# Fused attention and feed-forward stage: separate PSUM banks after attention, a shorter lag, another order

**Trace summary.** One profiled execution on the slowest core, in us unless ns is written; L12 is line 12 of the kernel. 1 busy time (PEld: TensorE's weight loads), 2 busy tenths in 40 slices (PEclk: granted clock), 3 DMA queues, 4 the chain that ended last, 5 costly groups with the idle time before them and its releaser, 6 DMA issues.

```text
span 1816.2 us, 50179 instructions
## 1 busy us (share of the span) xinstructions
PE 1585.6 (87%) x20035; PEld 1204.6 (66%) x20035; DVE 1185.0 (65%) x2955; ACT 991.7 (55%) x1855; POOL 696.2 (38%) x573
## 2 busy tenths in 40 slices
PE   5999999993999999679999999999999999996444
PEld 3777777772677777567777677777777777774222
DVE  5788888984211221276789888878888777776432
ACT  3777777751333333145566666665666665564222
POOL 2336666775000000276555444444444333331000
PEclk9999999985999999889999999999999999998555
DMA  9999910012444444210000000000000000000000
GB/s 294 400 387 379 373 60 25 31 32 83 131 148 148 148 148 148 68 39 27 19 18 18 17 23 19 20 23 20 19 21 21 14 11 14 11 11 7 6 6 12
DMA packets 86884, 154.25 MB, mean 85 GB/s; under 512 B 10448, under 2 KB 33104, under 8 KB 86416
## 3 DMA queue, kind: packets, MB, share of 16 engines
q1 hardware_dynamic: 74352, 123.85, 20.4%
q0 software_dynamic: 11312, 27.02, 4.5%
q10 hardware_dynamic: 1008, 0.40, 0.1%
HBM read 57.64 MB, written 93.59 MB: 83 GB/s over the span
## 4 chain that ended last, share of the span: by engine, by line
PE 28%; ACT 11%; DVE 10%; issue 9%; POOL 1%; ACTq 0%; DMA 0%; DVEq 0%; POOLq 0%
PE L1psY L1110 5%; PE L1psM L1159 4%; PE L1psT L1151 4%; PE L1psY L1117 4%; PE L1psS L1128 3%; ACT L1KT L1244 3%; DVE L1am L1507 2%; ACT L1qT L1300 2%; DVE L1sc L1453 2%; PE L1psY L1102 2%; PE L1psF L1174 2%; DVE L1top L1460 2%; ACT L1hs L1289 2%; ACT L1OT L1270 2%; PE L1psF L1181 1%
## 5 line engine op out<-in xcount | busy, mean ns | idle before, releaser
L1576 POOL TENSOR_TENSOR L1sc<-L1sc,L1rden 128x1024 f32<-128x1024 f32 x64 | 133.7, 2089 | 245.0 <-DVE L1rden L1469 244.9
L911 ACT ACTIVATE GhT<-GpsH,Gwx 128x512 f32<-128x512 f32 x156 | 107.2, 687 | 189.0 <-PE GpsH L887 188.5
L1571 POOL TENSOR_TENSOR L1sc<-L1sc,L1top 128x1024 f32<-128x1024 f32 x64 | 121.8, 1903 | 195.4 <-DVE L1top L1460 195.4
L788 POOL TENSOR_TENSOR L0sc<-L0sc,L0top 128x1024 f32<-128x1024 f32 x64 | 121.6, 1900 | 154.8 <-DVE L0top L546 154.7
L1110 PEld LDWEIGHTS L1psY<-L1xnT,L1WQ 128*128 128x128 f32 x1024 | 125.4, 193 | 79.3 <-ACT L1xnT L1239 74.9
L1110 PE MATMUL L1psY<-L1xnT,L1WQ 128*128 128x128 f32 x1024 | 149.4, 290 | 30.7 <-ACT L1xnT L1239 30.7
L1294 ACT ACTIVATE L1z<-L1psF,L1nround,L1scl 128x512 f32<-128x512 f32 x64 | 49.7, 777 | 231.4 <-DVE L1scl L1515 231.4
L927 DVE TENSOR_TENSOR Gyg<-GpsY,Gwx 128x512 f32<-128x512 f32 x39 | 27.0, 692 | 227.9 <-PE GpsY L894 227.9
L894 PEld LDWEIGHTS GpsY<-Gwx,GhT 128*128 128x128 f32 x1248 | 145.3, 192 | 17.7 <-issue 17.7
L1102 PE MATMUL L1psY<-L1cx,L1WK 128*128 128x128 f32 x1024 | 137.0, 278 | 10.3 <-DMA L1cx<-in_ctxT 10.3
L894 PE MATMUL GpsY<-Gwx,GhT 128*128 128x128 f32 x1248 | 145.6, 275 | 0.0
(11 more groups left out here) (233 smaller groups left out, 3757.6 us busy)
## 6 DMA issues: line engine op xcount, KB each, us to landing
rows_in<-L0zero SPq DMA_DIRECT2D x1, 34560.0 KB, 95.6
rows_out<-L0zero SPq DMA_DIRECT2D x1, 34560.0 KB
Gwx<-in_experts SPq DMA_DIRECT2D x39, 579.0 KB, 4.2
Gxg<-rows_in SPq DMA_DIRECT2D x39, 256.0 KB, 4.3
rows_out<-Gyg POOLq DMA_DIRECT2D x39, 256.0 KB, 4.3
L1cx<-in_ctxT SPq DMA_DIRECT2D x64, 64.0 KB, 1.8
out<-X SPq DMA_DIRECT2D x64, 64.0 KB, 1.7
L0ctxT<-in_ctxT SPq DMA_DIRECT2D x1, 2560.0 KB, 19.4
```

Of the source, the lines that this page charges most:

```text
L788: nc.gpsimd.tensor_tensor(sc[:, t % 4, :, :], sc[:, t % 4, :, :], top[:, t % 2, :].unsqueeze(2).broadcast_to([P, H, S]), ALU.subtract).the ...
L1571: nc.gpsimd.tensor_tensor(sc[:, t % SR, :, :], sc[:, t % SR, :, :], broad(top[:, t % 2, :]), ALU.subtract).then_inc(s["shifted"], 1)
L1576: nc.gpsimd.tensor_tensor(sc[:, t % SR, :, :], sc[:, t % SR, :, :], broad(rden[:, t % 2, :]), ALU.mult).then_inc(s["probs_ready"], 1)
```

**Timings so far.**

| | us |
|---|---|
| time, median of 3 runs | 1818.35 (1818.03 to 1822.97) |
| the profiled execution, its own time | 1817.86 |
| its span | 1816.2 |
| TensorE (PE) busy | 1585.6 (87%) |
| VectorE (DVE) busy | 1185.0 (65%) |
| ScalarE (ACT) busy | 991.7 (55%) |
| GpSimd (POOL) busy | 696.2 (38%) |

**Task.**

```python
# layer 1, attention: 16 heads of 64, keys and values from ctx_1024
fq = (q @ w_q).reshape(batch, seq_q, HEADS, ATTN).transpose(0, 2, 1, 3)
fk = (k @ w_k).reshape(batch, seq_k, HEADS, ATTN).transpose(0, 2, 1, 3)
fv = (v @ w_v).reshape(batch, seq_k, HEADS, ATTN).transpose(0, 2, 1, 3)
f = jnp.einsum('bhqd,bhkd->bhqk', fq, fk) / jnp.sqrt(jnp.float32(ATTN))
f = f + jnp.where(mask == 0, jnp.float32(-1000000000.0), jnp.float32(0.0))
ps = jax.nn.softmax(f, axis=-1)
attns = jnp.einsum('bhqk,bhkd->bhqd', ps, fv)
...
return attns @ out_w.T + out_b

# layer 1, feed-forward: quantised products around a convolution of width 3
h = bit_linear(x, w1)
h = depthwise_conv1d(h.transpose(0, 2, 1), conv_w, conv_b)
h = h.transpose(0, 2, 1)
h = jax.nn.silu(h)
return bit_linear(h, w2)

# the last two of four residual steps
x = x + jnp.tanh(g_xattn[1]) * _L1_xattn_ref(_layernorm(x, axis=-1), ctx_1024, ctx_1024, ...)
x = x + jnp.tanh(g_ffn[1]) * _L1_ffn_ref(_layernorm(x, axis=-1), ...)
```

**Change tried.** Once attention has ended (step LAST = 67 on) each kind of feed-forward piece has a bank of its own among those that attention held, and hidden blocks alternate between two. In these steps the last product (project) comes at the end of TensorE's list. The lags of the feed-forward are three steps shorter (13 to 20 steps become 10 to 17), and its preparation on VectorE is spread nine operations a step over three steps instead of five over five. TensorE turns the normalised x between the two halves of the probabilities, and does both halves of v before the feed-forward's last product; ScalarE follows the first of these. VectorE adds attention's output to x at the end of the step in which it is made rather than at the start of the next. Four tiles' rows instead of eight are gathered before the first step, and up to step 5 further gathers are issued behind GpSimd's normalisation.

```diff
--- before.py
+++ after.py
@@ -1038,11 +1038,11 @@
         rows_in = [sem(f"rows_in{w}") for w in range(YR)]
 
 
-        NORMS = [(0, 2), (2, 4), (4, 8), (8, 12), (12, 16)] + [(i, i + 8) for i in range(16, NT, 8)]
-        FIRST_FETCHES = 8
+        NORMS = [(0, 2), (2, 4), (4, 6), (6, 8), (8, 12), (12, 16)] + [(i, i + 8) for i in range(16, NT, 8)]
+        FIRST_FETCHES = 4
         collects = {}
         for t in range(2, NT):
-            k = 0 if t < 4 else 1 if t < 8 else max(2 + (t - 8) // 2, t - 13)
+            k = 0 if t < 4 else max(1 + (t - 4) // 2, t - 13)
             collects.setdefault(k, []).append(t)
         fetches = {}
         for k, ts in collects.items():
@@ -1050,12 +1050,23 @@
 
 
         LN, LX, LV, LT, LO = 0, 1, 2, 3, 4
-        FN, FX, FH, FT, FB = 8, 13, 14, 19, 20
+        FN, FX, FH, FT, FB = 7, 10, 11, 16, 17
+        LAST = NT + LT
         STEPS = NT + FB
         NORM_OPS, FFN_OPS = 17, 25
 
         def chunk(t):
             return next(c for c, (lo, hi) in enumerate(NORMS) if lo <= t < hi)
+
+        def bank(stage, t):
+
+            k = t + {"xq": FX, "hidden": FH, "turn": FT, "back": FB}[stage]
+            if k < LAST:
+                return "F", psF
+            if stage == "hidden":
+                return (("F", psF), ("T1", psT[:, 1, :, :].rearrange("p i f -> p (i f)")))[k % 2]
+            return {"xq": ("Y1", psY[:, 1, :]), "turn": ("T0", psT[:, 0, :, :].rearrange("p i f -> p (i f)")),
+                    "back": ("Y0", psY[:, 0, :])}[stage]
 
         def tile(k, lag):
             return k - lag if 0 <= k - lag < NT else None
@@ -1081,7 +1092,8 @@
         @block.tensor
         def _(pe):
             mm = nc.tensor.matmul
-            freed = {"M": None, "F": None}
+            freed = {"M": None, "F": None, "T0": (s["OT_ready"], 2 * NT), "T1": (s["OT_ready"], 2 * NT),
+                     "Y0": (s["v_ready"], 2 * NT), "Y1": (s["v_ready"], 2 * NT)}
 
             def take_bank(bank, sem, value):
                 if freed[bank]:
@@ -1162,30 +1174,34 @@
 
             def turn_xq(g):
                 pe.wait_ge(s["xq_ready"], g + 1)
-                take_bank("F", s["xqT_ready"], g + 1)
+                name, ps = bank("xq", G4 * g)
+                take_bank(name, s["xqT_ready"], g + 1)
                 for i in range(G4):
-                    last = nc.tensor.transpose(psF[:, i * P:(i + 1) * P], xq[:, g % 2, i, :], ident[:])
+                    last = nc.tensor.transpose(ps[:, i * P:(i + 1) * P], xq[:, g % 2, i, :], ident[:])
                 last.then_inc(s["x_ps"], 1)
 
             def hidden(n):
                 g, m = n // FM, n % FM
                 pe.wait_ge(s["xqT_ready"], g + 1)
-                take_bank("F", s["conv"], n + 1)
-                mm(psF[:], W1[:, m * P:(m + 1) * P], xqT[:, g % 2, :], start=True, stop=True).then_inc(s["h_ps"], 1)
+                name, ps = bank("hidden", n)
+                take_bank(name, s["conv"], n + 1)
+                mm(ps[:, :], W1[:, m * P:(m + 1) * P], xqT[:, g % 2, :], start=True, stop=True).then_inc(s["h_ps"], 1)
 
             def turn_h(t):
                 g, i = t // G4, t % G4
                 pe.wait_ge(s["hs_ready"], FM * (g + 1))
-                take_bank("F", s["z_out"], t + 1)
+                name, ps = bank("turn", t)
+                take_bank(name, s["z_out"], t + 1)
                 for m in range(FM):
-                    last = nc.tensor.transpose(psF[:, m * P:(m + 1) * P], hs[:, g % 2, m, i * P:(i + 1) * P], ident[:])
+                    last = nc.tensor.transpose(ps[:, m * P:(m + 1) * P], hs[:, g % 2, m, i * P:(i + 1) * P], ident[:])
                 last.then_inc(s["t_ps"], 1)
 
             def turn_back(t):
                 pe.wait_ge(s["z_out"], t + 1)
-                take_bank("F", s["q_out"], t + 1)
+                name, ps = bank("back", t)
+                take_bank(name, s["q_out"], t + 1)
                 for m in range(FM):
-                    last = nc.tensor.transpose(psF[:, m * P:(m + 1) * P], z[:, t % 2, m, :], ident[:])
+                    last = nc.tensor.transpose(ps[:, m * P:(m + 1) * P], z[:, t % 2, m, :], ident[:])
                 last.then_inc(s["b_ps"], 1)
 
             def project(t):
@@ -1202,10 +1218,12 @@
                     project_k(tx, 0)
                 if tt is not None:
                     turn_probs(tt, 0)
+                if tx is not None:
+                    turn_x(tx)
+                if tt is not None:
                     turn_probs(tt, 1)
                 if tx is not None:
                     project_k(tx, 1)
-                    turn_x(tx)
                 if n is not None:
                     hidden(n)
                 if tx is not None:
@@ -1218,10 +1236,9 @@
                     turn_back(tb)
                 if tv is not None:
                     project_v(tv, 0)
-                if tb is not None:
+                    project_v(tv, 1)
+                if tb is not None and k < LAST:
                     project(tb)
-                if tv is not None:
-                    project_v(tv, 1)
                 if tx is not None:
                     scores(tx)
                 if k >= FX and (k - FX) % G4 == 0 and k - FX < NT:
@@ -1230,6 +1247,8 @@
                     project_out(tt)
                 if th is not None:
                     turn_h(th)
+                if tb is not None and k >= LAST:
+                    project(tb)
 
         @block.scalar
         def _(act):
@@ -1272,14 +1291,14 @@
             def take_xqT(g):
                 act.wait_ge(s["x_ps"], g + 1)
                 wait(act, s["h_ps"], FM * (g - 1))
-                nc.scalar.activation(xqT[:, g % 2, :], psF[:], ACT.Copy).then_inc(s["xqT_ready"], 1)
+                nc.scalar.activation(xqT[:, g % 2, :], bank("xq", G4 * g)[1][:, :], ACT.Copy).then_inc(s["xqT_ready"], 1)
 
             def centre(n):
 
                 m = n % FM
                 act.wait_ge(s["h_ps"], n + 1)
                 wait(act, s["hs_ready"], n - FM + 1)
-                nc.scalar.activation(hc[:, m, :], psF[:], ACT.Identity, bias=cb[:, m:m + 1],
+                nc.scalar.activation(hc[:, m, :], bank("hidden", n)[1][:, :], ACT.Identity, bias=cb[:, m:m + 1],
                                      scale=taps[:, m, 1:2]).then_inc(s["c_act"], 1)
 
             def tanh(n):
@@ -1291,13 +1310,13 @@
             def rounding(t):
                 act.wait_ge(s["scl_ready"], t + 1)
                 wait(act, s["b_ps"], t - 1)
-                nc.scalar.activation(z[:, t % 2, :, :].rearrange("q m f -> q (m f)"), psF[:], ACT.Identity, bias=nround[:, 0:1],
+                nc.scalar.activation(z[:, t % 2, :, :].rearrange("q m f -> q (m f)"), bank("turn", t)[1][:, :], ACT.Identity, bias=nround[:, 0:1],
                                      scale=scl2[:, t:t + 1]).then_inc(s["z_out"], 1)
 
             def take_z(t):
                 act.wait_ge(s["b_ps"], t + 1)
                 wait(act, s["o_ps"], t - 1)
-                nc.scalar.activation(qT[:, t % 2, :, :].rearrange("f m q -> f (m q)"), psF[:], ACT.Identity,
+                nc.scalar.activation(qT[:, t % 2, :, :].rearrange("f m q -> f (m q)"), bank("back", t)[1][:, :], ACT.Identity,
                                      bias=nround[:, 1:2]).then_inc(s["q_out"], 1)
 
             act.wait_ge(s["consts"], 1)
@@ -1308,10 +1327,12 @@
                     take_k(tx, 0)
                 if tt is not None:
                     take_probs(tt, 0)
+                if tx is not None:
+                    take_xnT(tx)
+                if tt is not None:
                     take_probs(tt, 1)
                 if tx is not None:
                     take_k(tx, 1)
-                    take_xnT(tx)
                 if n is not None:
                     centre(n)
                 if tv is not None:
@@ -1438,8 +1459,10 @@
                         if (i - jobs[0]) * 5 // len(jobs) == j:
                             norm1(c, i)
                 for g in range(NG):
-                    if 0 <= k - (G4 * g + FN) < 5:
-                        ffn_in(g, 5 * (k - (G4 * g + FN)) + j)
+                    first = 9 * (k - (G4 * g + FN))
+                    for i in range(max(first, 0), min(first + 9, FFN_OPS)):
+                        if (i - first) * 5 // 9 == j:
+                            ffn_in(g, i)
 
             def layernorm(t):
                 dve.wait_ge(s["norm1_step"], done1[chunk(t)])
@@ -1481,7 +1504,7 @@
 
                 m = n % FM
                 dve.wait_ge(s["c_act"], n + 1)
-                h = psF[:].rearrange("f (b i) -> f b i", i=S)
+                h = bank("hidden", n)[1][:, :].rearrange("f (b i) -> f b i", i=S)
                 c = hc[:, m, :].rearrange("f (b i) -> f b i", i=S)
                 vec.scalar_tensor_tensor(c[:, :, 1:S], h[:, :, 0:S - 1], taps[:, m, 0:1], c[:, :, 1:S], ALU.mult,
                                          ALU.add).then_inc(s["c_1"], 1)
@@ -1504,7 +1527,7 @@
 
             def largest(t):
```

(26 more changed lines are left out.)

**Effect.** The kernel now needs 6.0% less time.

The kernel after takes 1708.5 us, median of 8 runs (1703.3 to 1711.74), the kernel before 1817.6 us, median of 8 (1814.99 to 1822.97). The ratio is 0.9396, 95% interval 0.9382 to 0.9411: 109 us less. The profiled execution took 1707.02 us, its span is 1705.4.

The account below looks back on a forecast made before the run. TensorE was taken to bound the attention steps, and a serial loop through bank F the steps after. Terms -67 + 9 - 25 - 3 = -86, cut to -78 for hand-overs, gave 1740 us, range 1715 to 1768.

Parts of the forecast that it names:

- The main cause: Steps after attention: all feed-forward pieces take bank F in turn, a serial 9.97 us loop; with own banks the pieces overlap.
- the late part: About 17 feed-forward-only steps after attention, about 142 us, become 14 steps and 75 us: 67 us less.
- The denser spreading of VectorE's preparation: Attention steps: nine small VectorE operations a step instead of five may bring new waits to an engine 77% busy.
- the new order's 0.8 us a step: Attention steps: TensorE's waits for xnT and qT can go; a good half counted, 25 us less in 56 steps.
- a loss in hand-overs: Whole kernel: some of the summed gain of 86 us will be lost in hand-overs, so 78 us is forecast.
- The new loop: Late steps with a hidden block: z to z over ScalarE and VectorE with own banks, about 5.3 us a step.
- The last group's preparation: Late part: the last group's VectorE work, which the long loop used to hide, adds about 7 us.
- The six steps without a hidden block: Late part with own banks: two turnings, maximum, scale and rounding, about 4.3 us a step, 26 us in all.
- More clock helps little: Late steps: TensorE should be granted more clock, which helps little, as the loop is elsewhere; no size given.
- three tiles' feed-forward: Moves from the late part into attention steps, where TensorE is the limit: about 3 us each, 9 us back.
- The strongest way to be slower: Denser VectorE jobs delay taps holding bank F; attention steps grow over 1.1 us, 60 us or more: 1825 us; slower 0.03.
- The start: Start of the fused stage: fewer gathers ahead save perhaps 3 us.

**Why the prediction had the cause and the direction, and too small a gain.**

The forecast was 1740 us, 1715 to 1768; the kernel takes 1708.5 where the kernel before takes 1817.6, below the range.

**The main cause: right.** In the kernel before all feed-forward pieces passed one PSUM bank in turn, and once attention had ended this made a step 9.97 us. With banks of their own a step is 4.62 us. Given to the kernel before, with the last product at the end of the late steps, the banks took the late part from 145.4 to 83.2 us and the kernel to 0.9649 of its time; taken from the kernel after, they put it back from 65.4 to 110.1 us, ratio 0.9650 instead of 0.9396. They are the largest part of the 109 us, 62 by themselves. The same late order with one bank made a step 9.67 us instead of 9.97, so it is not the cause. The Trainium skill (PSUM — Partial Sum Buffer, PSUM bank collisions raise a hardware error) says that two engines must not touch one bank and 32-partition quadrant at once, so a shared bank has to be handed on by semaphores, as this kernel does; no run here tried it without.

**The steps that failed.** The largest single error is in the attention steps. The denser spreading of VectorE's preparation was counted as a cost, as the reason why only a good half of the new order's 0.8 us a step would stay. Measured, it is a gain of 24.2 us by the profiles, 15 by the medians. The other two are sizes: the late part was put 13 us too long, and 8 us were taken off the gain as a loss in hand-overs, of which the stretches of the trace show nothing.

**The late part: the mechanism right, the size 13 us short.** I said that 142 us become 75. Measured: 145.4 and 65.4. Of the 13 us, 3.4 are the late part of before. The rest is the new one:

- The new loop was put at 5.3 us a step and takes 4.62, in eight steps 5.4 us less. The sum took the durations of six operations and added 0.9 us for the scale and hand-overs. By the timeline of one such step these take 0.5: 0.04 from the centring to the first tap, 0.03 to the second, 0.43 from the maximum to the rounding. The other 0.27 are rows that overlap where one operation follows another of its engine that it doesn't depend on: the centring starts 0.67 us after a 0.78 us rounding, the silu 0.66 after a 0.74 us tap, the maximum 0.60 after a 0.68 us silu. The second tap needs the first and starts 0.77 us after it, behind its 0.74. A loop is best added up from start to start.
- The last group's preparation was put at 7 us on top; the three steps that hold it took 5.4, 5.9 and 6.3 us instead of 4.62, which is 3.7.
- The six steps without a hidden block took 24.7 us to the end of the span instead of 26.

**More clock helps little: right with own banks.** Two late steps in a row show it in the kernel after (its timeline; a turning on TensorE, then the rounding that ends the step). The granted clock was 0.63 of full speed on average over the first and 1.00 over the second, and the turning took 1.06 and 0.60 us:

```profile
1657.62 0.78 ACT L1313 ACTIVATE L1z<-L1psT,L1nround,L1scl 128x512 f32<-128x512 f32 x1 [3.66 <-DVE L1scl L1538]
...
1660.00 1.06 PE L1196 MATMUL L1psT<-ident,L1hs 128*128 128x128 f32 x4
...
1662.24 0.78 ACT L1313 ACTIVATE L1z<-L1psT,L1nround,L1scl 128x512 f32<-128x512 f32 x1 [1.40 <-DVE L1scl L1538]
...
1663.56 0.60 PE L1196 MATMUL L1psT<-ident,L1hs 128*128 128x128 f32 x4
...
1666.86 0.78 ACT L1313 ACTIVATE L1z<-L1psT,L1nround,L1scl 128x512 f32<-128x512 f32 x1 [2.08 <-DVE L1scl L1538]
```

Both steps are 4.62 us: the loop lies on ScalarE and VectorE. With one shared bank it is otherwise. There TensorE's pieces stand in the chain, at a granted clock of 0.50 all the while, so part of the way from 9.97 to 4.62 us can be clock that came with the banks. No run parts the two.

**The attention part: three terms wrong.** I counted 9 us more for three tiles' feed-forward and 25 us less for the new order, 16 less in all. It was 28.6 less.

- The cost of the shorter lag was 17.3 us, not 9 (the kernel after against the same with lags of 13 to 20 and the same spreading). Three tiles at 2.8 us of TensorE, by the rows of one step, are 8.4. The rest is in the steps, 13.67 us against 13.49, 0.18 each over some 46 steps. With 18.5 us won late, the shorter lag is worth about nothing: medians 0.9396 and 0.9419, intervals overlapping.
- The order and the gathers together gave 21 us without the denser spreading, near the 25, but this was luck. The two waits of TensorE named in the forecast (for the turned x and for the last product's input, 0.8 us a step) did go, and in their place the output product's wait for VectorE's residual grew from 7.0 to 39.0 us in 600, 0.17 to 0.91 us a step. What shortened the step by 0.46 us is mostly TensorE's own busy time, 13.4 to 13.0 us a step. Put back alone, turning x late costs 27 us by the medians, and the last feed-forward product between the halves of v 21.
- The spreading of VectorE's preparation, nine operations a step over three steps instead of five over five, brings down just that new wait: from 39.0 us in 43 steps to 20.1 in 44.5, 0.46 us a step less, and the step is 13.49 us instead of 13.95, the same 0.46. With both, the attention part is 45.2 us shorter (887.3 to 842.1), which is all of the 0.8 us a step in 56 steps and not half.

The traces show how. Once in four steps VectorE runs the last operation of the preparation (L1442, over 128x512, it ends the rounding of x). With five a step its place is right ahead of the residual, and there it takes 2.38 us, beside GpSimd's multiplication; with nine a step its place in the step is earlier, and it is done before that multiplication starts. The two kernels in this order, lag of before in both:

```profile
1228.02 2.21 POOL L1599 TENSOR_TENSOR L1sc<-L1sc,L1rden 128x1024 f32<-128x1024 f32 x1 [4.50 <-DVE L1rden L1490]
...
1228.41 2.38 DVE L1442 SCALAR_TENSOR_TENSOR L1xq<-L1xd,L1inv 128x512 f32<-128x512 f32 x1
...
1231.04 0.34 DVE L1542 SCALAR_TENSOR_TENSOR X<-L1psM,L1inv,X 128x128 f32<-128x128 f32 x1
...
1231.52 2.02 PE L1171 MATMUL L1psM<-L1WO,L1OT 128*128 128x128 f32 x16 [1.71 <-DVE X L1542]
```

```profile
1216.95 0.68 DVE L1442 SCALAR_TENSOR_TENSOR L1xq<-L1xd,L1inv 128x512 f32<-128x512 f32 x1
...
1217.88 2.22 POOL L1601 TENSOR_TENSOR L1sc<-L1sc,L1rden 128x1024 f32<-128x1024 f32 x1 [5.07 <-DVE L1rden L1492]
1218.26 0.34 DVE L1544 SCALAR_TENSOR_TENSOR X<-L1psM,L1inv,X 128x128 f32<-128x128 f32 x1
...
1219.02 2.05 PE L1171 MATMUL L1psM<-L1WO,L1OT 128*128 128x128 f32 x16
```

By the timelines from 1000 to 1600 us, 11 of 43 steps of the first kernel are of this kind and hold 19.0 of its 39.0 us of waiting; the 12 such steps of the second have no wait, and the other steps wait about 20 us in both. So the gain is the place of one large operation more than the number of small ones. No run moved that operation alone.

The strongest way to be slower that I named, that these jobs hold the taps and with them the feed-forward's bank, did not happen: at 1000 to 1600 us TensorE has no wait for a tap.

**The start: right and small.** From the stage's first gather to the first bias addition it is 24.2 us before and 20.8 after, 3.4 less for 3 forecast; with own banks alone and the gathers of before it is 24.5. The first bias addition itself comes only 2.2 us sooner, since the stage's first gather was 1.2 us later in that execution.

**The allowance: wrong.** I took 8 us off the gain for hand-overs. The sum was -86 and the trace says -110.8 (2.2, 28.6 and 80.0). 13 us of the gap are the late part, 12.6 the attention part; the allowance widened it.

**What to carry to other kernels.**

Where stages of a pipeline share a buffer to save room, look at what becomes free when the other stages end: from there on the buffer can be split, and the loop that remains is added up from start times, not from durations. Moving work from a serial tail into a stretch whose engine is full costs time there: here 17.3 us against 18.5 won, once own banks had made the tail fast. Another spacing of VectorE's operations was worth as much here as a new order of TensorE's, because a wait for a late, short operation (a 0.34 us residual) holds the full engine. And a wait that is removed can come back at the next hand-over: before counting the gain, look at which bank or buffer is shared there.

**What the hardware showed that I had not expected.**

VectorE's subtraction of the mean over 128x512, both inputs in SBUF, takes 0.68 us alone and 2.39 us when it starts while GpSimd multiplies 128x1024. The timeline of the kernel after, in an attention step and in the late part, where GpSimd is idle:

```profile
1337.98 2.43 POOL L1601 TENSOR_TENSOR L1sc<-L1sc,L1rden 128x1024 f32<-128x1024 f32 x1 [4.03 <-DVE L1rden L1492]
...
1338.57 2.39 DVE L1425 TENSOR_TENSOR L1xd<-X,L1mean 128x512 f32<-128x512 f32 x1
...
1340.88 0.34 DVE L1544 SCALAR_TENSOR_TENSOR X<-L1psM,L1inv,X 128x128 f32<-128x128 f32 x1
...
1649.58 0.68 DVE L1425 TENSOR_TENSOR L1xd<-X,L1mean 128x512 f32<-128x512 f32 x1
```

The multiplication ends at 1340.41 and the subtraction 0.55 us later, as if it had waited; the residual comes behind it, and TensorE waits for that. The Trainium skill (GPSIMD Engine Reference, Specifications) says that GpSimd's SBUF interfaces are shared with VectorE, with contention for VectorE instructions that have two SBUF inputs; the trace agrees. It is not new with the change: in the kernel before it met the last operation of the preparation (line 1421, median 2390 ns, with 625 ns at its shortest).

Is this subtraction the extra cost of the shorter lag? The steps are 13.49 us with the lag of before and 13.67 with the shorter one, and the waits for the residual 20.1 and 27.5 us in 600, 0.17 us a step. At 1000 to 1600 us the subtraction takes 2.4 us in all 11 groups with the shorter lag and in 6 of 11 with the other. But in the 5 groups where it is free there, a tiny operation over 128x4 meets the multiplication in its place and takes 1.87 us, and TensorE waits as long (1.22 us against 1.15). So the subtraction isn't the extra cost. The difference is in another step of each group of four tiles, the one with the last operation of the preparation. With the lag of before it has no wait for the residual in any group. With the shorter lag it falls, in 5 of 11 groups, into the same step as the variances for the layernorm of eight tiles. That operation over 128x8 then meets the multiplication right ahead of the residual:

```profile
1243.02 0.69 DVE L1442 SCALAR_TENSOR_TENSOR L1xq<-L1xd,L1inv 128x512 f32<-128x512 f32 x1
...
1244.33 1.86 DVE L1392 SCALAR_TENSOR_TENSOR L1nv<-L1nv 128x8 f32<-128x8 f32 x1
1246.11 0.34 DVE L1544 SCALAR_TENSOR_TENSOR X<-L1psM,L1inv,X 128x128 f32<-128x128 f32 x1
```

With the other lag the variances fall into a step without that operation and take 0.42 us:

```profile
1231.92 0.42 DVE L1392 SCALAR_TENSOR_TENSOR L1nv<-L1nv 128x8 f32<-128x8 f32 x1
1232.26 0.34 DVE L1544 SCALAR_TENSOR_TENSOR X<-L1psM,L1inv,X 128x128 f32<-128x128 f32 x1
```

In the five steps of the first kind TensorE waits 1.59 us each for the residual, 7.9 us in all, and in the five of the second 0.12 us each. That is about the whole difference of 7.4 us. This is read from the traces; no run moved these operations alone, so as a cause it is not shown.
